# Row sums of a local attention's softmax: from a VectorE reduction to the accumulator of the ScalarE exponentials

**Profiler page.** The page is one execution under the profiler, slowest core; times in us unless marked ns, Lnnn a source line. Parts: engine busy times, 40 slices in busy tenths (PEclk is TensorE's granted clock), DMA queues, the critical chain, the costliest instruction groups (busy, mean ns, idle before and its releaser), DMA issues. The chain is left out here.

```text
span 2938.8 us, 44319 instructions
## 1 busy us (share of the span) xinstructions
PE 2425.8 (83%) x15642; PEld 1127.4 (38%) x15642; DVE 1932.6 (66%) x2731; ACT 1541.9 (52%) x2905; POOL 630.6 (21%) x1192
## 2 busy tenths in 40 slices
PE   6986566899999999689986999997777877866668
PEld 3543243122222222257762333333346446534523
DVE  4544666999999998221127777773776487468577
ACT  2552452488888888533341777776354356342221
POOL 1770000000000000000010122221564085104256
PEclk7987776799999999989995999999889999978789
DMA  2220003311111110000003222220100000010000
GB/s 79 78 50 0 8 0 95 66 44 48 45 30 46 48 44 7 4 1 1 1 3 91 54 72 68 56 68 5 48 26 2 16 19 2 1 28 2 1 0 15
DMA packets 61975, 93.39 MB, mean 32 GB/s; under 512 B 25108, under 2 KB 37431, under 8 KB 61756
## 3 DMA queue, kind: packets, MB, share of 16 engines
q1 hardware_dynamic: 54108, 86.06, 10.9%
q10 hardware_dynamic: 7648, 4.50, 0.8%
HBM read 75.81 MB, written 10.49 MB: 29 GB/s over the span
## 5 line engine op out<-in xcount | busy, mean ns | idle before, releaser
L861 DVE TENSOR_REDUCE l1a_core_mpart<-l1a_core_psA 128x1 f32<-128x1024 f32 x512 | 601.3, 1220 | 66.1 <-PE l1a_core_psA L778 66.1
L845 ACT ACTIVATE l1a_core_prob<-l1a_core_psB 128x512 f32<-128x512 f32 x1024 | 552.1, 597 | 125.7 <-PE l1a_core_psB L791 124.1
L1203 ACT ACTIVATE l2a_core_prob<-l2a_core_psB 128x384 f32<-128x384 f32 (+3 forms) x656 | 304.4, 528 | 150.9 <-PE l2a_core_psB L1141 145.5
L1226 DVE TENSOR_REDUCE l2a_core_mpart<-l2a_core_psA 128x1 f32<-128x1024 f32 (+4 forms) x352 | 292.0, 879 | 55.8 <-PE l2a_core_psA L1125 54.4
L802 PE MATMUL l1a_core_psV<-l1a_core_prob,l1a_core_vh 128*32 128x512 f32 x2048 | 273.6, 606 | 0.1
L791 PE MATMUL l1a_core_psB<-l1a_core_qh,l1a_core_kh 75*128 75x512 bf16 x640 | 193.6, 384 | 0.8 <-ACT l1a_core_prob L845 0.8
L1157 PE MATMUL l2a_core_psV<-l2a_core_prob,l2a_core_vh 128*32 128x256 f32 (+3 forms) x1856 | 172.2, 426 | 0.5
L1982 DVE SCALAR_TENSOR_TENSOR X<-l1e_psO,W,X 128x128 f32<-128x128 f32 x128 | 36.0, 344 | 200.7 <-PE l1e_psO L1939 200.7
L1971 ACT ACTIVATE l1e_h<-l1e_psH,l1e_w_b 128x512 f32<-128x512 f32 x128 | 87.7, 689 | 136.4 <-PE l1e_psH L1932 136.4
L1070 POOL TENSOR_SCALAR_AFFINE_SELECT l2a_core_prob<-l2a_core_prob 128x128 f32<-128x128 f32 x256 | 74.1, 293 | 331.7 <-ACT l2a_core_prob L1203 327.8
L1939 PEld LDWEIGHTS l1e_psO<-l1e_w_w,l1e_h 128*128 128x128 f32 x1024 | 118.7, 192 | 13.4 <-issue 13.4
(11 more groups left out here) (703 smaller groups left out, 4458.1 us busy)
## 6 DMA issues: line engine op xcount, KB each, us to landing
l2f_tab<-in_rotary SPq DMA_DIRECT2D x32, 128.0 KB, 2.0
l0a_core_qh<-qparts SPq DMA_DIRECT2D x36, 96.0 KB
l0a_core_kh<-kparts SPq DMA_DIRECT2D x36, 96.0 KB
l1a_core_qa<-qparts SPq DMA_DIRECT2D x32, 96.0 KB
l1a_core_ka<-kparts SPq DMA_DIRECT2D x32, 96.0 KB
l2a_core_qa<-qparts SPq DMA_DIRECT2D x32, 96.0 KB
l2a_core_ka<-kparts SPq DMA_DIRECT2D x32, 96.0 KB
l1a_core_qh<-qparts SPq DMA_DIRECT2D x30, 96.0 KB
```

Of the source, the lines that this page charges most:

```text
L845: nc.scalar.activation(prob[u % (2 * PER_KB)][:], psB[u % 3][:], ACT.Exp, scale=scale).then_inc(b_exped, 1)
L861: nc.vector.tensor_reduce(mpart[:, n // 2, n % 2:n % 2 + 1], psA[i % 2][:], AX.X, ALU.max).then_inc(a_freed, 1)
L1203: nc.scalar.activation(prob[n % RING][:, 0:cols], psB[n % 3][:, 0:cols], ACT.Exp, scale=scale).then_inc(b_exped, 1)
L1226: ins = nc.vector.tensor_reduce(mpart[:, place, part:part + 1], psA[i % 2][:, lo * P:hi * P], AX.X, ALU.max)
```

**Old kernel.**

| what | us |
|---|---|
| median of 3 runs (2938.81 to 2941.96) | 2940.56 |
| the profiled execution's own time | 2940.56 |
| span of the profile | 2938.8 |
| busy, whole span: PE / DVE / ACT / POOL | 2425.8 / 1932.6 / 1541.9 / 630.6 |
| attention core, first layer, 2169.3 to 2264.0: PE / DVE / ACT / POOL | 70.3 / 74.4 / 55.3 / 47.2 |
| attention core, second layer, 2422.8 to 2518.0: PE / DVE / ACT / POOL | 69.7 / 74.0 / 55.3 / 48.1 |

**Computes.**

```python
x = x + _L2_ffn_ref(_layernorm(x, axis=-1), ...)
# in each of its DEPTH = 2 layers, with WINDOW = 64:
bk, bv = (look_around(bk), look_around(bv))        # the block before, and this one
sim = jnp.einsum('bhwid,bhwjd->bhwij', bq, bk)
mask = (i < j) | (i > j + WINDOW) | (j == -1)
sim = jnp.where(mask, -jnp.finfo(sim.dtype).max, sim)
attn = jax.nn.softmax(sim, axis=-1)
out = jnp.einsum('bhwij,bhwjd->bhwid', attn, bv)
```

**Change tried.** The exponentials write their row sums themselves, through `accum_out`, into the buffer that the reduction wrote. The reduction and its semaphore go. ScalarE now waits for the reciprocal and the scaling of tile n-2 before the exponentials of tile n, since they write that buffer. VectorE takes the reciprocal of tile n in iteration n, behind the copies of n-2, where it took sum and reciprocal of tile n-1 before; the residual addition goes ahead of the copies.

```diff
--- before.py
+++ after.py
@@ -3293,7 +3293,6 @@
         st.sem(n) for n in ("rq_ready", "scored", "max_ready", "nmx_ready", "exped", "den_ready", "p_scaled",
                             "p_turned", "p_ready")]
     back_ready, pv_done, o_ready, w_done, added = [st.sem(n) for n in ("back_ready", "pv_done", "o_ready", "w_done", "added")]
-    summed = st.sem("summed")
 
     def at(h):
         return (h % 2) * CH + (h // 2) * P
@@ -3397,12 +3396,15 @@
             for n in range(NT + 3):
                 if n < NT:
                     act.wait_ge(nmx_ready, n + 1)
+                    if n >= 2:
+                        act.wait_ge(den_ready, n - 1)
+                        act.wait_ge(p_scaled, n - 1)
                     if n >= 3:
                         act.wait_ge(p_turned, 2 * (n - 2))
                     for h in range(BH):
                         nc.scalar.activation(prob[n % 3][:, at(h):at(h) + P], psS[n % 2][:, at(h):at(h) + P], ACT.Exp,
-                                             scale=rq[:, n, h:h + 1],
-                                             bias=nmx[n % 2][:, h % 2, h // 2:h // 2 + 1]).then_inc(exped, 1)
+                                             scale=rq[:, n, h:h + 1], bias=nmx[n % 2][:, h % 2, h // 2:h // 2 + 1],
+                                             accum_out=den[n % 2][:, h % 2, h // 2:h // 2 + 1]).then_inc(exped, 1)
                 if n >= 3:
                     o_out(n - 3)
 
@@ -3422,11 +3424,6 @@
 
             def divide(t):
                 dve.wait_ge(exped, BH * (t + 1))
-                if t >= 2:
-                    dve.wait_ge(p_scaled, t - 1)
-                nc.vector.tensor_reduce(den[t % 2][:], prob[t % 3].rearrange("p (e j n) -> p e j n", e=2, j=NJ), AX.X,
-                                        ALU.add).then_inc(summed, 1)
-                dve.wait_ge(summed, t + 1)
                 nc.vector.reciprocal(den[t % 2][:], den[t % 2][:]).then_inc(den_ready, 1)
 
             def lay_p(t):
@@ -3445,12 +3442,12 @@
             for n in range(NT + 4):
                 if n < NT:
                     maxima(n)
+                if 0 <= n - 4 < NT:
+                    add_row(n - 4)
                 if 0 <= n - 2 < NT:
                     lay_p(n - 2)
-                if 0 <= n - 4 < NT:
-                    add_row(n - 4)
-                if 0 <= n - 1 < NT:
-                    divide(n - 1)
+                if n < NT:
+                    divide(n)
     st.close()
```

**Forecast.** It took one loop of 6.0 us per tile as the bound: 15 steps are 90 us against 83, tile 0 ends 0.7 later, about 8 per layer, 16 in all, plus 1 or 2 for handshakes: 2958 us, range 2944 to 2985.

**After the run.** New time over old: 1.0061, so slower.

| | median us | spread |
|---|---|---|
| before, beside it | 2941.26 | 2938.81 to 2942.45 |
| the changed kernel | 2959.94 | 2955.76 to 2961.39 |

The ratio is 1.0061, 95% interval 1.0041 to 1.0083: 18.7 us slower, which is 0.6%. The profiled execution took 2965.03 us with a span of 2962.6 us, so it is one of the longer ones.

A forecast was written before the change was run, and what follows sets the result against it.

The forecast's parts named there:

- A single loop of 6.0 us per tile: Local attention core: reciprocal 0.26, GpSimd start 0.15, scaling 1.90, maxima 0.06 and exponentials 3.63 form one circle of 6.0 us.
- Each accumulator read adds 0.09 us to its exponential: ScalarE in the attention core: 0.09 us added to each of eight exponentials, raising 2.91 us per tile to 3.6.
- reads that hide fully behind the next exponential: Fast rival for ScalarE's accumulator reads: step 5.3 us, fifteen make 79.5, time 2934 us; faster at all had chance 0.12.
- reads that stop the pipelining: Slow rival for ScalarE's accumulator reads: 0.47 + 0.19 us each, steps of 7.7 us, some 3010 us; no own chance.
- Fifteen steps of 6.0 us in place of fifteen of 5.53: Exponentials of one layer's 16 tiles: 90 us against 83 from tile 0's end to the last tile's.
- The second loop: Attention core: ScalarE's output copy, PV, transposes, projection and copies of P, about 5.9 us, no longer hiding anything.
- The drain: End of each layer's attention core, from the last exponentials to the last addition: stays some 14 us.
- The sum: Both layers of the attention core: about 8 us more per layer, 16 in all, plus 1 or 2 for handshakes.
- uneven handshakes: Allowance for uneven waits between engines in the attention core: 1 or 2 us in all.

**Why the prediction was right, and where its steps were off.**

The prediction said 2958 us with a range of 2944 to 2985, slower with a chance of 0.75; measured were 2959.94 us against 2941.26. The main cause of the 18.7 us is the new place of the reciprocal in VectorE's order, not the move of the sums to ScalarE. Three runs show it. With the sums taken by the accumulator but VectorE's old order kept, the kernel took 2921.28 us, 21.6 less than the kernel before beside it. With the reduction kept and only VectorE's order changed, it took 2976.44 us, 33.5 more. With the change as it is, but the residual addition back behind the copies, it took 2955.91 us, 11.4 more than before and 6.9 less than the changed kernel beside it. Of the new order, then, the addition's place is worth about 7 us and the reciprocal's place some 33 us (21.6 + 11.4, from two chips, each against the kernel before on its own). What the addition's place costs with the reciprocal at its old place was not measured. The change adds a gain and a larger loss.

Step by step:

- **A single loop of 6.0 us per tile forms, from the reciprocal over GpSimd's scaling and the negated maxima to the exponentials: right.** The reciprocals stand 5.97 us apart in the steady part, 5.78 before. Before, the exponentials ran beside the loop: from the end of GpSimd's scaling over the transposes, the copies, the residual addition and the reduction to the next reciprocal it was 3.53 us. Now the exponentials with their reads stand there, 3.66 us, so taking 1.2 us of reduction out of the loop gained nothing. The loop in the trace is reciprocal, GpSimd's scaling (1.90 us), the negated maxima that end within 0.02 us of it, eight exponentials with their reads. It was read from two rows of the kernel before: a small VectorE instruction of 0.94 us that ended together with GpSimd's. Holding the scaling back until those maxima were done cut that instruction to 0.17 us, the step to 5.19 us and the time to 2936.02 us, 6.9 less than before. The Trainium skill, "SBUF — State Buffer", section "SBUF: two separate sides", has VectorE and GpSimd share one pair of ports under an exclusive lock, which a VectorE instruction with two SBUF inputs needs against a GpSimd instruction that reads SBUF. The trace agrees: this instruction reads two SBUF tensors, and takes 0.94 us beside the scaling and 0.17 us without it.
- **Each accumulator read adds 0.09 us to its exponential: right.** From start to start the exponentials with reads are 0.44 us apart (3.06 us over seven), those without 0.35. From the first exponential to the reciprocal it is 3.66 us with reads and 2.93 us in the kernel that keeps the new order and leaves out all row sums; its step was 5.24 us and its time 2937.82 us. So the reads cost 0.73 us per step where the new order has put them into the loop. The prediction had two rivals, reads that hide fully behind the next exponential (2934 us) and reads that stop the pipelining (3010 us). Both fall.
- **Fifteen steps of 6.0 us in place of fifteen of 5.53, 7 us more per layer: right, a little low, and for a reason it did not name.** The 5.53 was an average over a layer. In the second layer the fifteen steps went from 82.9 to 91.1 us, 8.2 more, and 6.0 of that lie in the first four (17.8 us before, 23.8 after). Before, the exponentials of tiles 0 and 1 ran in one go of 5.71 us; after, those of tile 1 start 5.90 us behind those of tile 0, 3.1 more than before, because the reciprocal of tile 0 now stands ahead of the maxima of tile 1. The eleven later steps added 2.2 us together.
- **The second loop, over the output copy, PV, transposes, projection and copies, is about 5.9 us long: too large.** In the run with the scaling held back all of this fitted into the step of 5.19 us, so at full clock it is no longer than that. It showed only where TensorE's clock fell.
- **The drain, from the last exponentials to the last addition, stays some 14 us: near as a number, but two effects that the prediction did not price nearly cancelled.** It was 18.9 and 14.8 us in the two layers before and 14.2 and 15.8 after. The reduction was gone from it; in its place the copies stood behind an addition that waits for the projection. With the addition put back behind the copies, the drain was 12.5 and 12.7 us, 1.7 and 3.1 less than in the changed kernel.
- **The sum.** 8 us per layer was forecast, and 1 or 2 in all for uneven handshakes. The core grew by 5.4 us in the first layer and by 9.7 in the second, 15.1 in all, and by 15.8 in a second profile of the same kernel. That the total met the forecast is in part luck: the steps of the first layer grew by 9.4 us, but its drain had run at the lower clock before the change (granted 0.74) and shrank by 4.7. Core and measured time agree within the noise: 15 to 16 us lie inside the 95% interval of the ratio, which is some 12 to 24 us, and single executions of the kernel before differ by 3.6 us on one chip and by more than 20 on two others.

**What to carry to other kernels.**

Moving a reduction into the accumulator of the producing instruction is one decision, and taking its consumer earlier in the queue is another: with the old order the first was worth 21.6 us here, and the new order spent all of that and 18.7 more. Before putting an instruction that waits for this tile's last result ahead of one that starts the next tile, follow the circle that it closes, and add each engine's share, also that of an engine which takes part only because a small instruction can't end beside it. Then look at the first and last tiles apart: per layer the start cost 6 us (four steps, with the lost head start of one tile) and the wait ahead of the copies 1.7 to 3.1 us at the end, and the steady step, which grew by 0.19 us, shows neither.

**What the runs showed of the hardware.**

- An accumulator read behind a 128 x 128 exponential is listed with 0.19 to 0.23 us, but adds 0.09 us from start to start.
- A wait added on GpSimd made the kernel faster: the 0.17 us instruction of VectorE that it lets through first took 0.94 us otherwise, and ScalarE stood still for it.
- TensorE's clock fell near the start of the layers. In the first layer of the changed kernel TensorE stood idle for 4.91 us until ScalarE's first output copy, and then ran at little more than half its rate. The windows view of that stretch (busy time of each engine, then the granted clock), its first PV and transposes, and the residual addition behind them:

```profile
2195.00:2207.00 12.00, 7.81 (x118) 6.97 (x119) 6.19 (x11) 8.05 (x34) 5.49 (x6) 0.72 0.01 2
```
```profile
2199.08 0.48 PE L3362 MATMUL l2f_core_psO<-V,l2f_core_back 128*64 128x64 f32 x4 [4.91 <-ACT l2f_core_oT L3393]
...
2200.99 1.97 PE L3349 MATMUL l2f_core_psP<-ident,l2f_core_prob 128*128 128x128 f32 x8
...
2203.99 0.29 DVE L3438 TENSOR_TENSOR l2f_R<-l2f_R,l2f_core_psW 128x128 f32<-128x128 f32 x1 [3.25 <-PE l2f_core_psW L3372]
```

The granted clock was 0.72 over these 12 us, a mean of the two levels 1.2 and 2.4 GHz, and 1.00 from 2225 to 2250. The eight transposes take 1.97 us here and 1.09 us at full clock, and this step is 6.91 us instead of 5.97: the addition waits 3.25 us for the projection, the copies follow it, and the reciprocal follows them without idle time, so here the path over PV, projection and copies is the longer one after all. Such a long step, of 6.7 to 7.6 us between the reciprocals, stands near the start of both layers in the kernels with the new order (6.9 in one layer, 7.6 in the other for the change; where the addition stood behind the copies again, 6.7 and 6.9), and of the second layer in the kernel before (7.3).
